# A block of attention, channel attention and two expert mixtures on eight cores: attention reordered around GpSimd's root, channel means on TensorE, a mixture's last sum ahead of wl pieces

## The chip, the cores and the metric

One Trainium2 chip, eight cores, one image per core (128 channels, 16 x 16 pixels). Each core runs the same program on its own image, and they exchange nothing. The metric is the device time in microseconds of the slowest core; lower is better. The engines of a core are TensorE (PE), VectorE (DVE), ScalarE (ACT), GpSimd (POOL) and SyncE (SP, which only issues DMAs here).

## The reference

For each image, in float32:

```python
x = x + conv_attention(ln_c(x))                 # deformable samples, 8 heads, 256 queries, 16 keys
t = tokens(x); t = t + experts0(ln_t(t)); x = image(t)
x = x + channel_attention(ln_c(x))
t = tokens(x); t = t + experts1(ln_t(t)); x = image(t)

def channel_attention(x):                       # x is 128 channels x 256 pixels
    d, e = max over pixels(x), mean over pixels(x)
    y = softmax(d[:, None] * d[None, :] + e[:, None] * e[None, :], axis=-1)
    f = alpha * (d @ y) + beta * (e @ y)
    return f broadcast over the pixels
def experts(x):                                 # 8 experts, top 2, all experts computed
    return sum over e of comb[:, e] * (gelu(x @ w1[e] + b1[e]) @ w2[e] + b2[e])
```

`conv_attention` makes q, derives 16 sampling positions per head from it (gelu, a small matrix, tanh), samples q bilinearly there, makes k and v from the samples, and does softmax attention of the 256 pixels over the 16 positions. The normalisations take mean and variance over the channels.

## The kernel before

**Stages.** The four stages follow one another: attention (`attention()` of every engine), the first mixture (`experts(0)`), the channel attention (`channels()`), the second mixture (`experts(1)`). Everything is written out by hand: each engine has its own instruction list, in order, and waits on semaphores. The tokens stand in two tiles of 128 (t = 0, 1).

**Weights.** The matmuls of the mixtures are made of three products, hi x hi, lo x hi and hi x lo. Each of 16 experts' weights (512 KB) comes in once as `raw` by SP (L303, a ring of six; a slot is reused once its wl pieces are made) and is split into `wh`, the rounded part, and `wl`, the rest. There are two pieces per expert, 32 in all (128 x 512). `wh` of experts 0 to 4 is made by ScalarE (L546, pieces 0 to 9), that of the others by a second, casting DMA that GpSimd issues (L906). `wl = raw - wh` is made by VectorE (L670, the pieces in `LO_DVE`: 0 to 4, 24, 25) or by GpSimd (L901, all others). The lists at L67 to L73 say how many pieces each engine makes at which point of its own order. In `experts(n)` GpSimd takes, for each expert, casts and pieces as `POOL_CASTS_WINDOW` and `POOL_LO_WINDOW` say, and then adds the expert's product to `acc` (L927).

**Normalisation.** `statistics` on VectorE (L677 for each tile, then L680 for each), GpSimd takes the inverse root (L911, `root(m)`), VectorE centres tile 1 (L685) and scales tile 0 (L687), ScalarE scales tile 1 (L540), and TensorE transposes both (L322, or L406 in `channels`).

**Attention.** Transposed tokens go through wq (L336) and once more transposed (L338, `qT`, copied by VectorE at L708). The offset matmul is L342, tanh L562, the distances L567 (four, ScalarE) and L714 to L722 (VectorE, to `smp`), the sampling matmul L350, the mask `msk` L726, `kvf` L729, k and v L357, their block forms L736 and L737 (`vbd_done`), the scores L363, the centred scores L747, the exponential L578, the division L755, the transposes of the attention L377, their copies `attT` L582 (ScalarE), and x1t L382. The first matmul of a mixture is L455.

**Between the mixtures.** GpSimd adds products 0 to 5 to `acc`, VectorE adds product 6 (L875) and product 7 (L879). TensorE makes the tokens of the sum directly (L393 from `acc`, L396 from the last product). After the normalisation TensorE transposes xn into two banks (L406). ScalarE takes the mean of one, VectorE the maximum of the other (L765). `de` (128 x 2) is transposed (L411), copied (L592), and its outer product with itself is the 128 x 128 score matrix (L415). `nmx` (L773) is its negated row maximum, L594 the exponential, then L775, L776 and the matmuls L420.

`keep_clock(n)` (L316) issues n idle matmuls on TensorE; `KEEP` says how many stand at each place. `link` makes VectorE wait for its own last instruction. `load_table` makes ScalarE load the table of a function.

## Time and profile before

| | us |
|---|---|
| median of 3 runs (lowest, highest) | 94.64 (94.29, 95.87) |
| the profiled execution | 94.71 |
| span of its slowest core (core 1) | 92.6 |
| busy on core 1: PE, DVE, ACT, POOL | 82.3, 61.3, 60.8, 49.8 |
| spans of cores 0 to 7 | 90.8, 92.6, 90.7, 92.5, 91.2, 90.4, 92.6, 90.9 |

The span runs from a core's first to its last instruction; what lies around it is in the device time. The page of the profile is that of core 1. Times in it count from the span's start. Busy time of PE includes the idle matmuls of `keep_clock`. An engine's instructions of one line that follow one another stand in one row with their count.

### The profile page before, as it was taken

To read this page: it belongs to the slowest core of one execution; us is meant where nothing else is said; L and a number is where in the kernel's file an instruction comes from. 1 tells how busy PE (TensorE), PEld (TensorE's weight loads), DVE (VectorE), ACT (ScalarE), POOL (GpSimd) and SP (SyncE) were. 2 spreads that over 40 slices of the span, in tenths; PEclk is the share of its full clock that TensorE was granted. 3 is DMA by queue.
4 is the path that set the end of the run, shared out by engine and by line. 5 is a ranking of instruction groups with operands and counts; after the bars stand their busy time and mean duration, and the time that the engine had idled before them with its cause. 6 is when DMAs were issued, how large, how long until landed. Compare 5 with 4: busy or idle time off the path is not lost.

```text
span 92.6 us, 1711 instructions; the slowest of 8 cores (90.4 to 92.6 us)
## 1 busy us (share of the span) xinstructions
PE 82.3 (89%) x560; PEld 66.8 (72%) x560; DVE 61.3 (66%) x171; ACT 60.8 (66%) x143; POOL 49.8 (54%) x58
## 2 busy tenths in 40 slices
PE   5938994698999999999999899589999999999960
PEld 2306650645399998999999754247997999999950
DVE  0053367984459844659997758565688579989780
ACT  2304499398459679999799313634997699687900
POOL 1030132920890979999999176297008989433300
PEclk9998599956999999999999999999999999999999
DMA  0989999999999999979993404300000000000001
GB/s 15 167 253 314 327 322 318 276 324 318 308 354 317 283 377 306 248 219 272 313 303 103 168 0 94 133 0 7 0 0 0 4 0 7 0 0 0 0 0 57
DMA packets 4616, 15.06 MB, mean 163 GB/s; under 512 B 512, under 2 KB 1152, under 8 KB 4608
## 3 DMA queue, kind: packets, MB, share of 16 engines
q1 hardware_dynamic: 2736, 8.78, 31.5%
q0 software_dynamic: 1584, 5.77, 20.2%
q10 hardware_dynamic: 288, 0.41, 2.2%
q8 instruction: 4, 0.07, 0.3%
q14 instruction: 4, 0.03, 0.1%
HBM read 14.83 MB, written 0.13 MB: 162 GB/s over the span
## 4 chain that ended last, share of the span: by engine, by line
PE 41%; POOL 22%; issue 14%; DVE 9%; ACT 7%; DMA 4%; POOLq 0%; DVEq 0%
POOL wl L901 16%; PE pH L316 5%; PE pY L425 5%; DMA xt_in<-in_xt 4%; PE pY L426 4%; PE pY L427 4%; PE pH L425 4%; PE pH L426 4%; PE pH L427 4%; POOL acc L927 3%; DVE wl L670 3%; ACT wh L546 2%; POOL rstd L911 2%; ACT L534 1%; PE pB L501 1%
## 5 line engine op out<-in xcount | busy, mean ns | idle before, releaser
L901 POOL TENSOR_TENSOR wl<-raw,wh 128x512 fp32r<-128x512 f32 x25 | 31.6, 1282 | 8.3 <-DVE comb L839 5.7
L614 ACT ACTIVATE pH<-pH,par 128x256 f32<-128x256 f32 x60 | 24.1, 451 | 3.5 <-PE pH L459 2.1
L851 DVE TENSOR_TENSOR hl<-pH,hh 128x512 fp32r<-128x512 f32 x30 | 20.4, 690 | 8.0 <-ACT hh L623 6.1
L316 PE MATMUL pH<-idle 128*128 128x512 bf16 x65 | 20.4, 452 | 0.9 <-DVE idle L881 0.9
L425 PE MATMUL pY<-hh,wh 128*128 128x256 f32 x64 | 18.8, 294 | 0.2
L426 PE MATMUL pY<-hh,wl 128*128 128x256 f32 x64 | 18.1, 283 | 0.0
L427 PE MATMUL pY<-hl,wh 128*128 128x256 f32 x64 | 18.1, 282 | 0.0
L425 PE MATMUL pH<-xh,wh 128*128 128x256 f32 x56 | 16.0, 286 | 0.0
L426 PE MATMUL pH<-xh,wl 128*128 128x256 f32 x56 | 15.8, 283 | 0.0
L427 PE MATMUL pH<-xl,wh 128*128 128x256 f32 x56 | 15.8, 282 | 0.0
L316 PEld LDWEIGHTS pH<-idle 128*128 128x128 bf16 x65 | 7.3, 115 | 8.6 <-issue 4.3
L623 ACT ACTIVATE hh<-pH 128x512 fp32r<-128x512 f32 x20 | 12.0, 599 | 1.7
L425 PEld LDWEIGHTS pY<-hh,wh 128*128 128x128 f32 x64 | 12.2, 191 | 0.7 <-issue 0.6
L426 PEld LDWEIGHTS pY<-hh,wl 128*128 128x128 f32 x64 | 12.2, 191 | 0.0
L427 PEld LDWEIGHTS pY<-hl,wh 128*128 128x128 f32 x64 | 12.2, 191 | 0.0
L426 PEld LDWEIGHTS pH<-xh,wl 128*128 128x128 f32 x56 | 10.7, 191 | 0.0
L427 PEld LDWEIGHTS pH<-xl,wh 128*128 128x128 f32 x56 | 10.7, 191 | 0.0
L425 PEld LDWEIGHTS pH<-xh,wh 128*128 128x128 f32 x56 | 10.7, 191 | 0.0
L927 POOL TENSOR_TENSOR acc<-acc,prod 128x256 f32<-128x256 f32 x10 | 7.4, 736 | 5.6 <-DVE prod L860 5.6
L906 POOL DMA_DIRECT2D wh<-in_weights x11 | 6.2, 574 | 7.7 <-DMA raw<-in_weights 5.4
L911 POOL TENSOR_TENSOR rstd<-mv,half 128x2 f32<-128x2 f32 x4 | 2.9, 714 | 12.3 <-DVE mv L680 12.1
L860 DVE SCALAR_TENSOR_TENSOR prod<-pY,par,cb 128x256 f32<-128x256 f32 x16 | 7.6, 477 | 0.8 <-ACT cb L608 0.7
(209 smaller groups left out, 120.2 us busy)
## 6 DMA issues: line engine op xcount, KB each, us to landing
raw<-in_weights SPq DMA_DIRECT2D x16, 512.0 KB, 7.2
wh<-in_weights POOLq DMA_DIRECT2D x11, 512.0 KB, 6.6
par<-in_params ACTq DMA_DIRECT2D x1, 249.5 KB, 7.2
par<-in_params ACTq DMA_DIRECT2D x1, 152.0 KB, 4.3
xt_in<-in_xt SPq DMA_DIRECT2D x1, 128.0 KB, 4.1
x_c<-in_x SPq DMA_DIRECT2D x1, 128.0 KB, 7.4
out<-x_moe SPq DMA_DIRECT2D x1, 128.0 KB, 1.7
```

Source lines behind the costliest of these rows:

```text
L316: mm(pH[1][:], idle[:].to_broadcast([P, P]), idle[:].to_broadcast([P, 4 * P]), start=True, stop=True)
L425: mm(bank, hi, mh, start=first, stop=False)
L426: mm(bank, lo, mh, start=False, stop=False)
L427: return mm(bank, hi, ml, start=False, stop=last)
L614: last = fn(one, one, ACT.Gelu, bias=col(f"b1_{n}")[:, t:t + 1])
L623: fn(ring(hh, K), unit_bank(u), ACT.Copy).then_inc(hi_act, 1)
L851: tt(ring(hl, K), unit, ring(hh, K).bitcast(F32), ALU.subtract).then_inc(lo_done, 1)
L860: stt(prod[:, e % 2], pY[e % 2][:, 0:PIX], col(f"b2_{n}")[:, e:e + 1], cb[:, e], ALU.add, ALU.mult)\
L901: tt(w_rows(wl, i), raw_rows(i), w_rows(wh, i).bitcast(F32), ALU.subtract).then_inc(w_lo["pool"], 1)
L906: nc.gpsimd.dma_start(flat(wh[e // E][:, e % E]), weights_in[e // E, e % E])\
L911: tt(rstd[:], mv[:, :, 1], half[:], ALU.pow).then_inc(root_done, 1)
L927: tt(acc[:], (resid[n] if e == 0 else acc)[:], prod[:, e % 2], ALU.add).then_inc(acc_done, 1)
```

## The change

- The start: SP waits for the tokens `xt_in` before it issues any weight load; ScalarE waits for them before it issues the second part of the parameters, and does so after its first table load. 12 idle matmuls instead of 10.
- Attention: the offset matmul comes ahead of the matmuls for `qT`. The copy of `qT` goes from VectorE to ScalarE, behind its four distances; two wh pieces follow it there, ahead of the load of the exponential's table. VectorE's pieces come down to 0 and 1 (one ahead of `msk`, one behind `kvf`). ScalarE makes no piece between `vo` and the exponential. The copy of the second `attT` goes to VectorE.
- GpSimd: a cast for experts 5 and 6 as their loads come, then it waits for `vbd_done`, makes two wl pieces, takes root(1), issues one cast, makes four pieces and issues four casts. In the first mixture its pieces are 2, 2, 2, 2, 1, 0; two follow after its last sum and ahead of root(2). In the second mixture they are 2, 2, 2, 2, 0, 0.
- `statistics`: each tile's aggregate directly behind its own statistic.
- Channels: one transpose for each tile instead of two. TensorE makes the mean over the pixels with a vector of 1/256, once as a column and once as a row repeated on all partitions, as soon as each tile is there. ScalarE copies the column and then the row multiplied by it (`mean_part`). TensorE transposes the maximum, broadcast to 128 columns; one VectorE operation multiplies it by the maximum and adds `mean_part`. Row maximum and exponential read the result from SBUF. VectorE's two pieces in this stage are gone, and `ade` is worked out behind `nmx`.

```diff
-LO_DVE = (0, 1, 2, 3, 4, 24, 25)
+LO_DVE = (0, 1)
-HI_PIECES = dict(samples=6, exp=1, x1t=3)
-LO_PIECES = dict(samples=2, kv=1, softmax=1, x1t=1, outer=2)
-POOL_CASTS_PACED = (2, 3, 4)
-POOL_CASTS_LATE = 4
-POOL_LO = dict(norm1=3, norm2=2, chexp=1, norm3=2)
-POOL_LO_WINDOW = ((2, 2, 2, 2, 1, 2), (2, 2, 2, 0, 0, 0))
+HI_PIECES = dict(dist=2, samples=4, x1t=4)
+LO_PIECES = dict(samples=1, kv=1)
+POOL_CASTS_PACED = (2, 3)
+POOL_CASTS_AFTER = 5
+POOL_LO = dict(softmax=2, norm1=4, acc=2, norm2=2, chexp=1, norm3=2)
+POOL_LO_WINDOW = ((2, 2, 2, 2, 1, 0), (2, 2, 2, 2, 0, 0))
-KEEP = dict(start=10, offsets=9, samples=4, softmax=6, norm=7, input=2, max=3, deT=2, outer=4, first=1, q=1)
+KEEP = dict(start=12, offsets=7, samples=4, kv=1, softmax=7, norm=7, input=2, outer=6, first=1, q=1)
...
             sp.dma_start(xt_in[:], xt).then_inc(xt_in_done, 16)
+            sp.wait_ge(xt_in_done, 16)
...
                 mm(pC[:, 0:PIX], col("wq"), xn_c[:], start=True, stop=True).then_inc(q_mm, 1)
-                for t in range(TT):
-                    last = mm(tile(pY[0], t), tile(xn_c, t), col("wq"), start=True, stop=True)
-                last.then_inc(qT_mm, 1)
                 pe.wait_ge(tm_done, 1)
                 mm(pA[:, 0:2 * GP], ones[:].to_broadcast([P, P]), tm[:].rearrange("p a g s -> p (a g s)"),
                    start=True, stop=True).then_inc(off_mm, 1)
+                for t in range(TT):
+                    last = mm(tile(pY[0], t), tile(xn_c, t), col("wq"), start=True, stop=True)
+                last.then_inc(qT_mm, 1)
...
                 for t in range(TT):
                     pe.wait_ge((xn0_done, xn1_done)[t], 3)
-                    for to in (pH[0], pB):
-                        transpose(tile(to, t), xn[:, t], ident).then_inc(xnc_mm, 1)
-                keep_clock(KEEP["max"])
+                    transpose(tile(pB, t), xn[:, t], ident).then_inc(xnc_mm, 1)
+                    mm(pH[0][:, P:P + 1], xn[:, t], per_pixel[:], start=t == 0, stop=t == TT - 1).then_inc(mean_mm, 1)
+                    mm(pH[2][:, 0:P], per_pixel[:].to_broadcast([P, P]), xn[:, t],
+                       start=t == 0, stop=t == TT - 1).then_inc(mean_row_mm, 1)
                 pe.wait_ge(max_done, 1)
-                pe.wait_ge(mean_done, 1)
-                transpose(pH[2][0:2, 0:P], de[:], ident).then_inc(deT_mm, 1)
-                keep_clock(KEEP["deT"])
-                pe.wait_ge(deT_sb, 1)
-                mm(pA[:, 0:P], deT[:], deT[:], start=True, stop=True).then_inc(outer_mm, 1)
+                transpose(pA[:, 0:P], de[:, 0:1].to_broadcast([P, P]), ident).then_inc(max_mm, 1)
                 keep_clock(KEEP["outer"])
...
+                act.wait_ge(qT_mm, 1)
+                fn(qT[:], pY[0][:, 0:PIX], ACT.Copy).then_inc(qT_done, 1)
+                weights_hi(HI_PIECES["dist"])
                 load_table(ACT.Exp)
                 weights_hi(HI_PIECES["samples"])
...
-                fn(junk[:], pH[0][:, 0:PIX], ACT.Copy, scale=1.0 / PIX, accum_out=de[:, 1:2]).then_inc(mean_done, 1)
-                act.wait_ge(deT_mm, 1)
-                fn(deT[:], pH[2][0:2, 0:P], ACT.Copy).then_inc(deT_sb, 1)
+                act.wait_ge(mean_mm, TT)
+                fn(de[:, 1:2], pH[0][:, P:P + 1], ACT.Copy).then_inc(mean_done, 1)
+                act.wait_ge(mean_done, 1)
+                act.wait_ge(mean_row_mm, TT)
+                fn(mean_part[:], pH[2][:, 0:P], ACT.Copy, scale=de[:, 1:2]).then_inc(mean_part_done, 1)
                 act.wait_ge(nmx_done, 1)
-                fn(chp[:], pA[:, 0:P], ACT.Exp, bias=nmx[:], accum_out=zs[:]).then_inc(chexp_done, 1)
+                fn(chp[:], scores_c[:], ACT.Exp, bias=nmx[:], accum_out=zs[:]).then_inc(chexp_done, 1)
...
             load_table(ACT.Gelu)
+            act.wait_ge(xt_in_done, 16)
+            act.dma_start(par[:, FIRST_PARAMS:NCOL], params[:, FIRST_PARAMS:NCOL]).then_inc(par_in, 16)
...
                     nc.vector.bn_stats(bns[:, m, t, 0:6], src[t]).then_inc(stats_done, 1)
-                dve.wait_ge(stats_done, (m + 1) * TT)
-                for t in range(TT):
+                    dve.wait_ge(stats_done, m * TT + t + 1)
                     last = nc.vector.bn_aggr(mv[:, t], bns[:, m, t])
...
                 red(de[:, 0:1], pB[:, 0:PIX], AX, ALU.max).then_inc(max_done, 1)
                 dve.wait_ge(max_done, 1)
-                dve.wait_ge(mean_done, 1)
+                dve.wait_ge(max_mm, 1)
+                dve.wait_ge(mean_part_done, 1)
+                link(stt(scores_c[:], pA[:, 0:P], de[:, 0:1], mean_part[:], ALU.mult, ALU.add))
+                red(nmx[:], scores_c[:], AX, ALU.max, negate=True).then_inc(nmx_done, 1)
                 link(ts(ade[:], de[:, 0:1], col("alpha"), None, ALU.mult))
                 link(stt(ade[:], de[:, 1:2], col("beta"), ade[:], ALU.mult, ALU.add))
-                weights_lo(LO_PIECES["outer"])
-                dve.wait_ge(outer_mm, 1)
-                red(nmx[:], pA[:, 0:P], AX, ALU.max, negate=True).then_inc(nmx_done, 1)
...
             for e in POOL_CASTS_PACED:
                 pool.wait_ge(*loaded(e))
                 weights_hi(1)
-            weights_hi(POOL_CASTS_LATE)
+            pool.wait_ge(vbd_done, 1)
+            weights_lo(POOL_LO["softmax"])
             root(1)
+            weights_hi(1)
             weights_lo(POOL_LO["norm1"])
+            weights_hi(POOL_CASTS_AFTER - 1)
             experts(0)
+            weights_lo(POOL_LO["acc"])
             root(2)
             weights_lo(POOL_LO["norm2"])
```

## Rows read from the trace of the kernel before

**Rows 1.** Head of the page: the slowest core and the range over cores.

```profile
span 92.6 us, 1711 instructions; the slowest of 8 cores (90.4 to 92.6 us)
```

**Rows 2.** Table of stretches, core 1: length, busy us (instructions) by engine, granted clock, DMA share, GB/s.

```profile
40.00:45.00 5.00, 5.00 (x45) 5.00 (x44) 4.12 (x8) 4.82 (x13) 4.98 (x6) 1.00 1.00 283
```

**Rows 3.** Timeline of core 1, attention: start us, us, engine, line, operation, count, [idle before].

```profile
0.93 4.41 PE L316 MATMUL pH<-idle 128*128 128x512 bf16 x10 [0.93 <-DVE idle L881]
...
4.99 0.48 DVE L677 BATCH_NORM_STATS2 bns<-xt_in 128x6 f32<-128x128 f32 x2 [3.87 <-DMA xt_in<-in_xt]
...
7.18 0.41 PE L322 MATMUL pH<-par,xn 128*128 128x128 f32 x2 [1.84 <-DVE xn L687]
...
8.83 0.43 DVE L705 TENSOR_TENSOR tm<-tg,off_mask 128x256 f32<-128x256 f32 x1 [1.52 <-ACT tg L558]
...
9.77 1.06 PE L342 MATMUL pA<-tm,ones 128*128 128x256 f32 x2
...
10.86 0.38 ACT L562 ACTIVATE th<-pA 128x256 f32<-128x256 f32 x1 [1.32 <-PE pA L342]
...
13.31 0.68 PE L350 MATMUL pH<-smp,qT 128*128 128x128 f32 x4
...
14.38 1.29 DVE L670 TENSOR_TENSOR wl<-raw,wh 128x512 fp32r<-128x512 f32 x2 [1.21 <-ACT wh L546]
...
15.59 0.28 DVE L726 TENSOR_TENSOR msk<-pH,par 128x128 f32<-128x128 f32 x1
...
25.66 0.39 PE L455 MATMUL pH<-xh,wh 128*128 128x256 f32 x1
```

**Rows 4.** Timeline of core 1, from the end of the first mixture to the second.

```profile
51.51 0.43 DVE L875 TENSOR_TENSOR acc<-acc,prod 128x256 f32<-128x256 f32 x1 [0.31 <-POOL acc L927]
...
52.60 0.39 PE L396 MATMUL pA<-par,prod 128*128 128x128 f32 x2
...
54.67 0.41 DVE L687 TENSOR_SCALAR xn<-pA,mv,rstd 128x128 f32<-128x128 f32 x1 [0.44 <-POOL rstd L911]
...
55.83 0.42 DVE L765 TENSOR_REDUCE de<-pB 128x1 f32<-128x256 f32 x1 [0.75 <-PE pB L406]
...
56.97 0.48 PE L415 MATMUL pA<-deT 2*128 2x128 f32 x2
...
58.67 0.37 ACT L594 ACTIVATE chp<-pA,nmx 128x128 f32<-128x128 f32 x1 [1.76 <-DVE nmx L773]
...
63.11 0.39 PE L455 MATMUL pH<-xh,wh 128*128 128x256 f32 x1
```

**Rows 5.** Timeline of core 5, VectorE, from the landing of the tokens.

```profile
3.30 0.49 DVE L677 BATCH_NORM_STATS2 bns<-xt_in 128x6 f32<-128x128 f32 x2 [2.19 <-DMA xt_in<-in_xt]
```

**Rows 6.** Timeline of core 7, TensorE and ScalarE, around the offset matmul.

```profile
8.10 0.70 PE L342 MATMUL pA<-tm,ones 128*128 128x256 f32 x2
...
8.83 0.38 ACT L562 ACTIVATE th<-pA 128x256 f32<-128x256 f32 x1 [0.71 <-PE pA L342]
```

**Rows 7.** Timeline of core 3, from the mask of the samples to the mixture.

```profile
16.04 0.28 DVE L726 TENSOR_TENSOR msk<-pH,par 128x128 f32<-128x128 f32 x1
...
19.63 0.50 ACT L578 ACTIVATE att<-att 128x128 f32<-128x128 f32 x2
...
20.77 0.49 DVE L755 TENSOR_TENSOR att<-att,rs 128x128 f32<-128x128 f32 x2
...
22.45 0.30 DVE L677 BATCH_NORM_STATS2 bns<-pB 128x6 f32<-128x128 f32 x1 [0.58 <-PE pB L382]
...
25.49 0.39 PE L455 MATMUL pH<-xh,wh 128*128 128x256 f32 x1
```

**Rows 8.** Timeline of core 1, GpSimd and VectorE, at the start of the first mixture.

```profile
24.23 3.74 POOL L901 TENSOR_TENSOR wl<-raw,wh 128x512 fp32r<-128x512 f32 x3
...
27.74 0.26 DVE L800 TENSOR_TENSOR shift<-top 128x2 f32<-128x2 f32 x1
```

**Rows 9.** Timeline of core 1, GpSimd, the cast that waits for the fourth load.

```profile
14.45 0.53 POOL L906 DMA_DIRECT2D wh<-in_weights  x1 [1.23 <-DMA raw<-in_weights]
```

More of the change, by code:

```diff
@@ L155, in metaformer @@
         ones = sb("ones", [P, 1])
+        per_pixel = sb("per_pixel", [P, 1])
         th = sb("th", [P, 2, GP])
@@ L169, in metaformer @@
         attT = sb("attT", [P, PIX])
-        junk = q
         xn_c = acc
@@ L175, in metaformer @@
         ade = sb("ade", [P, 1])
-        deT = sb("deT", [2, P])
+        mean_part = sb("mean_part", [P, P])
+        scores_c = sb("scores_c", [P, P])
         nmx = sb("nmx", [P, 1])
@@ L231, in metaformer @@
         exp_done, att_done, vo_mm, vo_sb = sem("exp_done"), sem("att_done"), sem("vo_mm"), sem("vo_sb")
-        attT_mm, attT_sb, xb_done, x1t_mm, x1c_mm = (sem("attT_mm"), sem("attT_sb"), sem("xb_done"), sem("x1t_mm"),
-                                                     sem("x1c_mm"))
+        attT_mm, attT0_sb, attT1_sb, xb_done = sem("attT_mm"), sem("attT0_sb"), sem("attT1_sb"), sem("xb_done")
+        x1t_mm, x1c_mm = sem("x1t_mm"), sem("x1c_mm")
         x2t_mm, xnc_mm, max_done, mean_done = sem("x2t_mm"), sem("xnc_mm"), sem("max_done"), sem("mean_done")
-        deT_mm, deT_sb, outer_mm, nmx_done, chexp_done = (sem("deT_mm"), sem("deT_sb"), sem("outer_mm"),
-                                                          sem("nmx_done"), sem("chexp_done"))
+        mean_mm, mean_row_mm, max_mm, mean_part_done = (sem("mean_mm"), sem("mean_row_mm"), sem("max_mm"),
+                                                        sem("mean_part_done"))
+        nmx_done, chexp_done = sem("nmx_done"), sem("chexp_done")
         wde_done, x3t_mm, f_mm = sem("wde_done"), sem("x3t_mm"), sem("f_mm")
@@ L336, in attention @@
                 mm(pC[:, 0:PIX], col("wq"), xn_c[:], start=True, stop=True).then_inc(q_mm, 1)
+                pe.wait_ge(tm_done, 1)
+                mm(pA[:, 0:2 * GP], ones[:].to_broadcast([P, P]), tm[:].rearrange("p a g s -> p (a g s)"),
+                   start=True, stop=True).then_inc(off_mm, 1)
                 for t in range(TT):
@@ L339, in attention @@
                 last.then_inc(qT_mm, 1)
-                pe.wait_ge(tm_done, 1)
-                mm(pA[:, 0:2 * GP], ones[:].to_broadcast([P, P]), tm[:].rearrange("p a g s -> p (a g s)"),
-                   start=True, stop=True).then_inc(off_mm, 1)
                 keep_clock(KEEP["offsets"])
@@ L358, in attention @@
                 mm(pA[:, POS:2 * POS], col("wv"), kvf[:], start=True, stop=True).then_inc(kv_mm, 1)
+                keep_clock(KEEP["kv"])
                 pe.wait_ge(q_sb, 1)
@@ L380, in attention @@
                 for t in range(TT):
-                    pe.wait_ge(attT_sb, t + 1)
+                    pe.wait_ge((attT0_sb, attT1_sb)[t], 1)
                     mm(x1t[t], tile(attT, t), vo[:], start=False, stop=True).then_inc(x1t_mm, 1)
@@ L573, in attention @@
                 fn(vo[:], pY[0][:, 0:P], ACT.Copy).then_inc(vo_sb, 1)
-                weights_hi(HI_PIECES["exp"])
                 for t in range(TT):
@@ L579, in attention @@
                 load_table(ACT.Gelu)
-                for t in range(TT):
-                    act.wait_ge(attT_mm, t + 1)
-                    fn(tile(attT, t), (pA, pH[0])[t][:, 0:P], ACT.Copy).then_inc(attT_sb, 1)
+                act.wait_ge(attT_mm, 1)
+                fn(tile(attT, 0), pA[:, 0:P], ACT.Copy).then_inc(attT0_sb, 1)
                 weights_hi(HI_PIECES["x1t"])
@@ L737, in attention @@
                 tt(vbd[:], spread(pA[:, POS:2 * POS], 1, HEADS), spread(group, 2, POS), ALU.mult).then_inc(vbd_done, 1)
-                weights_lo(LO_PIECES["softmax"])
                 dve.wait_ge(sim_mm, 1)
@@ L755, in attention @@
                     tt(heads(att, t), heads(att, t), spread(heads(rs, t), 2, POS), ALU.mult).then_inc(att_done, 1)
-                weights_lo(LO_PIECES["x1t"])
+                dve.wait_ge(attT_mm, 2)
+                nc.vector.tensor_copy(tile(attT, 1), pH[0][:, 0:P]).then_inc(attT1_sb, 1)
                 statistics(1, x1t)
@@ L763, in channels @@
                 normalise(2, x2t)
[L764 removed]
+                dve.wait_ge(xnc_mm, TT)
                 red(de[:, 0:1], pB[:, 0:PIX], AX, ALU.max).then_inc(max_done, 1)
                 dve.wait_ge(max_done, 1)
[L768 removed]
+                dve.wait_ge(max_mm, 1)
+                dve.wait_ge(mean_part_done, 1)
+                link(stt(scores_c[:], pA[:, 0:P], de[:, 0:1], mean_part[:], ALU.mult, ALU.add))
+                red(nmx[:], scores_c[:], AX, ALU.max, negate=True).then_inc(nmx_done, 1)
                 link(ts(ade[:], de[:, 0:1], col("alpha"), None, ALU.mult))
                 link(stt(ade[:], de[:, 1:2], col("beta"), ade[:], ALU.mult, ALU.add))
[L771 to L773 removed]
                 dve.wait_ge(chexp_done, 1)
@@ L882, in _ @@
             nc.vector.memset(ones[:], 1.0)
+            nc.vector.memset(per_pixel[:], 1.0 / PIX)
             attention()
```

5 lines of the change are left out of this document (removed).

## The prediction

> **What bounds the kernel now.** I read the page's head first: the slowest core spans 92.6 us and the fastest 90.4 [rows 1]. The profiled execution took 94.71, so 2.1 us lie outside the span; the median of the runs shown is 94.64, so a sum made against 94.71 needs no correction. Then the table of stretches: inside a mixture TensorE issues 45 matmuls in 5 us without a gap, at granted clock 1.00 [rows 2]. The two mixtures are bound by TensorE, and the change takes nothing from their matmuls. What can move is the attention (up to L455 at 25.66), the passage between the mixtures (L396 at 52.60 to L455 at 63.11, 10.51 us) and the hand-over into it [rows 3, 4].
>
> Next the timelines of several cores. The tokens reach VectorE at 4.99 on core 1 and at 3.30 on core 5, though both ask for them at the same point of the program [rows 3, 5]; this 1.7 is most of the 2.2 between the spans. On core 1 the idle matmuls end by 5.4, TensorE then waits for the first transposes at 7.18 [rows 3], and later runs at its half level for a while: from the offset matmul L342 to tanh L562 takes 1.09 there (9.77 to 10.86), 0.73 on core 7 (8.10 to 8.83) [rows 3, 6].
>
> **The change, part by part, as a clock of the slowest core.**
>
> *Start.* SP holds back all weights, and ScalarE the second half of the parameters, until the tokens are in. A landing that varied between 3.30 and 4.99 should come to 3.3 to 3.7 everywhere. From tokens to transposes takes 7.18 - 4.99 = 2.19, plus 0.1 (statistics, below): 5.6 to 6.1. But 12 idle matmuls instead of 10 stand ahead, 0.44 each (4.41 for ten): 0.93 + 12 x 0.43 = about 6.05 [rows 3]. I take 6.05, to which both come: 1.1 earlier than before. With no gap on TensorE here I take full clock for what follows.
>
> *Offsets.* The offset matmul goes ahead of the transposed q. It then waits only for tm (L705: 8.83 + 0.43 = 9.26, so 9.34, which is 2.16 after L322); I take 2.2. Tanh follows 0.73 later [rows 3, 6]. The copy of the transposed q goes to ScalarE, behind the four distances, and lies beside VectorE's work on the others: nothing; uncovered it would cost the 0.4 of such a copy.
>
> *Samples.* From tanh to L350 takes 2.45 and its four parts 0.7, so the mask L726 could start 3.15 after tanh. It started 4.73 after, because two wl pieces (1.29) stood in front, themselves waiting for a wh piece that ScalarE makes behind a table load [rows 3]. Now one piece stands there, and its wh comes ahead of the table load: estimated 2.3 after tanh, the wl piece done by 3.1. That saves 1.6, and nothing if the piece comes 1.6 late. The second piece lies beside the k and v matmuls, as one did before.
>
> *Softmax.* Mask to exponential took 3.59 on core 3; a wh piece goes from in front of the exponential, 0.12 by estimate: 3.47. Exponential to L677 stays 2.82, L677 to L455 3.04, plus 0.1 [rows 7]. ScalarE's copy of the second attT goes to VectorE; it lies beside TensorE's work on the first tile: nothing.
>
> *Statistics.* Each tile's aggregate now stands between the two statistics. Two statistics took 0.48 where one takes 0.30 [rows 3, 7], so an overlap of 0.12 is lost and an aggregate comes in between, with another taken off the end. I price 0.1 for each of the four normalisations; bounds 0 and 0.3.
>
> *GpSimd.* It now makes wl pieces (1.25 each: three in 3.74 [rows 8]) in new places, and this costs VectorE. L800 shows why: an operation on two elements, both inputs in SBUF, took 0.26 and ended at 28.00, right after GpSimd's run of pieces at 24.23 + 3.74 = 27.97 [rows 8]. VectorE waited for the running piece. *First place:* two pieces ahead of root(1), behind a cast that waits for the fourth weight load. That was issued at 14.45 [rows 9]; weights start later now, so I estimate 15.3, and pieces until 17.1 and 18.4. L755 falls due 1.14 after the exponential [rows 7], at 16.8, inside the first piece. Cost between 0.2 (to that piece's end) and 1.5 (to the second's); I take 0.45, nearer the first. *Second place:* four pieces where there were three, and one DMA issue later: from 0.85 before L455 to 4.2 after it, where the three ended 2.31 after. L800 comes 2.08 after L455 and is held until its piece ends at 2.9. Behind it stand ScalarE's tanh of the shift and the hl pieces that TensorE waits for: 0.85 lost, bounds 0 and 2.1 (held to the last piece). *Third:* two pieces between the last sum of the mixture on GpSimd and root(2). L875 stood 0.31 behind that sum [rows 4]; since the sum is now ahead of the pieces that goes (-0.25), but L875 has two SBUF inputs and a piece may hold it. I take +0.4, bounds -0.25 and 1.1.
>
> The Trainium skill (SBUF — State Buffer, section Who interferes with whom) says that a VectorE instruction with two SBUF inputs excludes a GpSimd instruction that reads SBUF, and that whichever issues second is blocked for the whole of the other. The row of L800 agrees; by that rule the pieces beside softmax and routing are not free, and without it these 1.7 us would be nothing.
>
> *Channels.* The old chain from L687 at 54.67 to the exponential at 58.67 is 4.00. The maximum ends at 56.25, the outer product at 57.45 [rows 4]; nmx could have ended by 57.8, so the two wl pieces in front of it cost 0.85. Between maximum and nmx stood a transpose, a copy and the outer product, 1.24; now a transpose (0.35 by estimate) and one VectorE operation for the scores (0.35): 0.5 less. Two more PE operations for each tile ahead of the maximum cost 0.05, two normalisations 0.2. The mean's copies lie beside the maximum's 0.42 and the transpose; if they came 0.2 later they would set the pace. The saving is 1.1 to 1.2, bounds 0.6 and 1.5: L396 to L455 takes 9.38.
>
> *Sum:* 6.05 + 2.2 + 0.73 + 3.15 + 3.47 + 2.82 + 0.45 + 3.14 = 22.0 for L455 (25.66 before). From it to L396 26.94 + 0.85 + 0.4 = 28.2: 50.2. Channels 9.38: 59.6. The rest as before, 92.6 - 63.11 = 29.5: span 89.1. With 2.1 outside: 91.2 us, 3.5 less than 94.71.
>
> **The rivals.** *The pieces fit beside VectorE.* Nothing is held: 1.7 to 1.9 less, 89.4 (89.0 to 90.2). For it: L800 waited only some 0.1, and [rows 8] show only one such wait. Against it: only its piece's last tenth was left then.
>
> *VectorE is held to the end of a whole run of pieces.* 1.05 more in softmax, 1.2 in routing, 0.7 at L875: 94.1 (92.8 to 94.7). The rows can't exclude it, since the wait seen fell in the last piece of a run.
>
> *The clock falls again.* TensorE idles about 1 us for the held L755; at the half level each microsecond at the start of the mixture costs 0.5, and the offset matmul showed 0.36 [rows 3, 6]. 1 to 2 more: 92.2 to 93.2.
>
> *GpSimd becomes the bound.* In a mixture it was already busy 4.98 of 5 us [rows 2]; four casts of 0.53 [rows 9] now come just ahead of its part there, so its pieces may be ready 2.1 later. TensorE stalls by what exceeds the margin, which is unshown: 0 to 2.1. This lies in the upper ends of the other cases.
>
> *Slower than before: root(1) is late.* It stands behind the fourth weight load, a cast and two pieces, 0.53 + 2.5. It falls due some 0.9 after L677, at 19.8, so for a fourth load after 16.8 each microsecond goes on the path. A shift of all loads by the 2.5 us for which SP waits would give 14.45 + 2.5 = 17.0, a cost of 0.2. To end above 94.7 the load must land after 20.3, 5.8 later than before: 95.5 us. Against it: tokens and parameters took a part of those first microseconds before as well.
>
> **How the numbers follow.** Forecast 0.45 (90.3 to 92.2), nothing held 0.22, held by runs 0.18, clock 0.10, root late 0.05. The range goes from 89.3 to 93.6: it leaves out part of the second case's lower half, the third's upper half and the last. Two per cent, about what can be told from no change, lies at 92.75. Faster by over 2%: the first two but for the GpSimd tail, half the clock case, a little of the third: 0.77. Within 2%: 0.20. Slower by over 2% (96.5): 0.03.
>
> **What would show it.** Tokens at VectorE by 3.7 on every core, and spans within 1 us of one another. L322 near 6.05. L726 3.15 after L562. L755 and L800 long, ending with a GpSimd piece, show the holding; 0.49 for both of L755 as before, and under 0.2 for L800, refute it. L455 near 22.0, L396 28.2 later, the next L455 9.4 after that. TensorE waiting for wl pieces, or a granted clock below 1 after 12 us, would make the time come out higher; a root on GpSimd that starts well over 0.1 after its mv speaks for the last rival.

## The result, and the profile after the change

| | before | after |
|---|---|---|
| median of 20 runs each on the same chip (lowest, highest) | 94.88 (93.75, 98.94) | 95.59 (94.42, 97.76) |
| ratio to before, 95% interval | | 1.0061 (1.0033 to 1.0089) |
| the profiled execution | 94.71 | 95.76 |
| spans of cores 0 to 7 | 90.8, 92.6, 90.7, 92.5, 91.2, 90.4, 92.6, 90.9 | 90.7, 92.9, 90.4, 92.4, 89.8, 93.7, 92.3, 91.9 |

The kernel became no faster, if anything 0.6% slower; the prediction of 91.2 us, and its range from 89.3 to 93.6, were wrong. In some executions the cores of one die run at a lower clock, whatever the kernel; the ratios leave these out, so that a median can stand above what its ratio says.

The spans now lie 3.9 us apart, where the prediction had them within 1 us. The page of the changed kernel is that of core 5. Its head, the busy time of each engine, and the granted clock in 40 slices of 2.34 us:

```profile
span 93.7 us, 1719 instructions; the slowest of 8 cores (89.8 to 93.7 us)
PE 81.4 (87%) x563; PEld 66.1 (71%) x563; DVE 61.7 (66%) x168; ACT 60.9 (65%) x142; POOL 56.0 (60%) x63
PEclk9999999997599999999999999999999999999999
```

GpSimd works 56.0 us (49.8 before), and the clock falls in two slices, from 21 to 26 us. The timeline of core 5 through the attention answers to [rows 3, 6, 7]:

```profile
6.09 0.41 PE L325 MATMUL pH<-par,xn 128*128 128x128 f32 x2 [0.29 <-DVE xn L690]
...
8.22 0.70 PE L342 MATMUL pA<-tm,ones 128*128 128x256 f32 x2 [0.39 <-DVE tm L708]
...
8.95 0.39 ACT L563 ACTIVATE th<-pA 128x256 f32<-128x256 f32 x1 [0.70 <-PE pA L342]
...
12.12 0.29 DVE L726 TENSOR_TENSOR msk<-pH,par 128x128 f32<-128x128 f32 x1 [0.21 <-PE pH L353]
...
16.04 1.15 ACT L547 ACTIVATE wh<-raw 128x512 fp32r<-128x512 f32 x2 [1.64 <-DMA raw<-in_weights]
...
17.25 0.50 ACT L581 ACTIVATE att<-att 128x128 f32<-128x128 f32 x2
...
17.62 0.53 POOL L907 DMA_DIRECT2D wh<-in_weights  x1 [0.58 <-DMA raw<-in_weights]
...
18.17 2.49 POOL L902 TENSOR_TENSOR wl<-raw,wh 128x512 fp32r<-128x512 f32 x2
...
18.39 2.62 DVE L754 TENSOR_TENSOR att<-att,rs 128x128 f32<-128x128 f32 x2
...
20.87 0.33 PE L382 MATMUL pA<-par,att 128*128 128x128 f32 x1 [3.94 <-DVE att L754]
...
22.15 0.30 DVE L681 BATCH_NORM_STATS2 bns<-pB 128x6 f32<-128x128 f32 x1 [0.43 <-PE pB L387]
...
22.91 3.06 PE L319 MATMUL pH<-idle 128*128 128x512 bf16 x7
...
26.66 0.39 PE L456 MATMUL pH<-xh,wh 128*128 128x256 f32 x1
```

To the mask all goes as the prediction said: L325 at 6.09 (6.05), mask 3.17 behind tanh (3.15). Then three things come. First, the exponential stands 5.13 behind the mask instead of 3.47, since ScalarE's two wh pieces at 16.04 waited 1.64 for a weight load. Second, the division L754 takes 2.62 instead of 0.49 and ends just behind GpSimd's two pieces (20.66). Third, TensorE has waited 3.94 for the division, which includes the 1.66 by which the exponential was late, and the seven idle matmuls that follow take 3.06, where they take 1.69 on core 4, whose L382 hardly waited (0.1). The table of stretches of core 5 has the clock (columns as in [rows 2]):

```profile
23.00:26.00 3.00, 3.00 (x10) 1.22 (x9) 0.85 (x3) 0.99 (x3) 2.81 (x4) 0.55 0.73 254
```

The granted clock of 0.55 is nearly the lower level (1.2 of 2.4 GHz). From the statistics to the first mixture matmul takes 4.51 (22.15 to 26.66), where 3.14 was forecast.

Core 5 again, later, from the hand-over on, which answers to [rows 4, 8]:

```profile
24.46 4.98 POOL L902 TENSOR_TENSOR wl<-raw,wh 128x512 fp32r<-128x512 f32 x4
...
28.71 0.76 DVE L800 TENSOR_TENSOR shift<-top 128x2 f32<-128x2 f32 x1
...
50.85 2.54 POOL L902 TENSOR_TENSOR wl<-raw,wh 128x512 fp32r<-128x512 f32 x2
...
52.60 1.06 DVE L875 TENSOR_TENSOR acc<-acc,prod 128x256 f32<-128x256 f32 x1
...
54.33 0.39 PE L401 MATMUL pA<-par,prod 128*128 128x128 f32 x2
...
56.51 0.41 DVE L690 TENSOR_SCALAR xn<-pA,mv,rstd 128x128 f32<-128x128 f32 x1 [0.44 <-POOL rstd L912]
...
57.90 0.42 DVE L765 TENSOR_REDUCE de<-pB 128x1 f32<-128x256 f32 x1 [0.98 <-PE pB L410]
...
58.91 0.35 DVE L769 SCALAR_TENSOR_TENSOR scores_c<-pA,de,mean_part 128x128 f32<-128x128 f32 x1 [0.58 <-ACT mean_part L595]
...
59.61 0.40 ACT L597 ACTIVATE chp<-scores_c,nmx 128x128 f32<-128x128 f32 x1 [0.84 <-DVE nmx L770]
...
64.26 0.39 PE L456 MATMUL pH<-xh,wh 128*128 128x256 f32 x1
```

On core 5 L456 is so late that L800 comes in the last of four pieces. Core 4, the fastest, shows what it costs where L456 is early (at 21.46):

```profile
20.63 5.00 POOL L902 TENSOR_TENSOR wl<-raw,wh 128x512 fp32r<-128x512 f32 x4
...
23.52 2.13 DVE L800 TENSOR_TENSOR shift<-top 128x2 f32<-128x2 f32 x1
...
26.81 0.36 PE L426 MATMUL pY<-hh,wh 128*128 128x256 f32 x1 [1.55 <-DVE hl L851]
```

L800 was issued in the third piece and ended with the fourth (25.63). TensorE waited 1.55, and L401 comes 29.06 behind L456 there (50.52), 27.67 on core 5, 26.94 before.

Against the forecast, core 5 lost 4.66 up to L456 (26.66 for 22.0), won 0.5 to L401 (27.67 for 28.2), and lost 0.55 in the channels (9.93 for 9.38); the rest (29.4) and the 2.1 outside the span came as forecast.

### The profile page after: what moved, and what is told of

It reads as the page before. It is cut to its first block, busy times and chain, and to the rows that moved or that the text cites. A ratio compares the mean times of both kernels' runs of the same rounds, so it can differ in the third digit from the quotient of the medians.

```text
span 93.7 us, 1719 instructions; the slowest of 8 cores (89.8 to 93.7 us)
## 1 busy us (share of the span) xinstructions
PE 81.4 (87%) x563; PEld 66.1 (71%) x563; DVE 61.7 (66%) x168; ACT 60.9 (65%) x142; POOL 56.0 (60%) x63
## 4 chain that ended last, share of the span: by engine, by line
PE 31%; POOL 26%; DMA 15%; issue 13%; DVE 6%; ACT 5%; SPq 1%; POOLq 0%; DVEq 0%; ACTq 0%
POOL wl L902 19%; DMA raw<-in_weights 12%; PE pY L426 5%; PE pY L428 4%; PE pY L427 4%; PE pH L426 4%; PE pH L427 4%; PE pH L428 4%; POOL wh L907 3%; DMA xt_in<-in_xt 3%; ACT wh L547 3%; DVE att L754 3%; POOL acc L928 3%; POOL rstd L912 2%; PE pB L502 1%
## 5 line engine op out<-in xcount | busy, mean ns | idle before, releaser
L902 POOL TENSOR_TENSOR wl<-raw,wh 128x512 fp32r<-128x512 f32 x30 | 37.8, 1283 | 7.5 <-DVE comb L839 5.7
L319 PE MATMUL pH<-idle 128*128 128x512 bf16 x64 | 19.5, 445 | 0.9 <-DVE idle L881 0.9
```

The lines of the kernel that those rows point to most:

```text
L319: mm(pH[1][:], idle[:].to_broadcast([P, P]), idle[:].to_broadcast([P, 4 * P]), start=True, stop=True)
L902: tt(w_rows(wl, i), raw_rows(i), w_rows(wh, i).bitcast(F32), ALU.subtract).then_inc(w_lo["pool"], 1)
```

## The experiments

The theory after this reading: VectorE is held by GpSimd's pieces to the end of a whole run of them, in softmax and in routing; how long depends on when the weight loads land; and the idle TensorE then loses its clock. Rivals: late loads cost in themselves, without any hold; or the parts that were meant to save (start, channels) don't.

**e1: the loads don't wait for the tokens** (the changed kernel otherwise).

```diff
-            sp.wait_ge(xt_in_done, 16)
...
+            act.dma_start(par[:, FIRST_PARAMS:NCOL], params[:, FIRST_PARAMS:NCOL]).then_inc(par_in, 16)
...
-            act.wait_ge(xt_in_done, 16)
-            act.dma_start(par[:, FIRST_PARAMS:NCOL], params[:, FIRST_PARAMS:NCOL]).then_inc(par_in, 16)
```

> The changed kernel, but SP issues the weight loads at once and ScalarE the second half of the parameters at once, as before the change; all else stays. Theory (late loads feed the stall: the wait for the tokens pushes the third and fourth load back by 1.5 to 3.5 us, GpSimd's two pieces slide under L754 and hold it): the fourth load is there by 14.7 on every core, the pieces end by 17.7, L754 is held for 1 us at most and the granted clock does not fall for it; the tokens land as late as 5.0 on an unlucky core, which costs up to 1.2 on the way to the exponential. In sum 94.0, 1.5 below the changed kernel. Rival (the wait is worth what it costs, the hold comes from the pieces alone): tokens 1.2 later and the hold still there, about 96.5.

Measured 93.16, ratio 0.984 (0.981 to 0.987). Tokens came at 3.72 to 4.37, later than in the changed kernel, and yet all spans were 90.2 to 90.9. GpSimd and the division on core 1:

```profile
14.88 2.49 POOL L900 TENSOR_TENSOR wl<-raw,wh 128x512 fp32r<-128x512 f32 x2
...
16.66 1.07 DVE L752 TENSOR_TENSOR att<-att,rs 128x128 f32<-128x128 f32 x2
```

The division falls due at the same time as in the changed kernel (16.66), but the pieces, 2.0 earlier, hold it by 0.6 instead of 2.5; no core loses its clock. Loads that don't wait for the tokens are worth 2 us here. e5 asks how much of that came through the hold and how much from the late loads in themselves.

**e2: the two pieces beside softmax back on VectorE**, one behind `vbd` and one behind the division, where it idles anyway. **e3: a shorter run behind root(1)**, two pieces instead of four. **e4: both.**

```diff
-LO_DVE = (0, 1)
-LO_PIECES = dict(samples=1, kv=1)
-POOL_LO = dict(softmax=2, norm1=4, acc=2, norm2=2, chexp=1, norm3=2)
+LO_DVE = (0, 1, 2, 3)
+LO_PIECES = dict(samples=1, kv=1, softmax=1, x1t=1)
+POOL_LO = dict(softmax=0, norm1=4, acc=2, norm2=2, chexp=1, norm3=2)
```

```diff
-POOL_LO = dict(softmax=2, norm1=4, acc=2, norm2=2, chexp=1, norm3=2)
-POOL_LO_WINDOW = ((2, 2, 2, 2, 1, 0), (2, 2, 2, 2, 0, 0))
+POOL_LO = dict(softmax=2, norm1=2, acc=2, norm2=2, chexp=1, norm3=2)
+POOL_LO_WINDOW = ((4, 2, 2, 2, 1, 0), (2, 2, 2, 2, 0, 0))
```

> The changed kernel, but pieces 2 and 3 of wl are made by VectorE, one ahead of the scores and one behind the division of the softmax, and GpSimd makes none ahead of root(1). Theory (L754 is held by GpSimd's pieces, TensorE then idles and its clock falls): L754 takes 0.49 for both tiles on every core, L456 comes at 21.7 to 22.3 unless a load is late, and no core has the half level around 23 to 26. But the four pieces behind root(1) now hold L800 by the full 2.1 us on every core, as on core 4 of the changed kernel (L800 2.13). In sum about 93.8. Rival (the loads are what is late, the hold only stands in their shadow): the slowest core still reaches L456 near 26 and the time stays at 95.5.

> The changed kernel, but GpSimd makes two pieces behind root(1) instead of four; the other two come in the first expert of its window, behind the routing. Theory (L800 is held to the end of the run of pieces): L800 takes 0.18 on every core, TensorE's waits for hl pieces go (0.3 to 0.4 on the late cores, 1.7 on the early ones). The slowest cores gain only 0.4 to 0.8: 95.0. Rival (TensorE waits for late wl pieces instead, since 6 and 7 are made later): TensorE waits for L902 in the first mixture and the time is 95.6 or more.

> Both of the last two edits together. Theory (two holds of VectorE by GpSimd's runs, the first with a fall of the clock behind it, make up nearly all that is missing from the forecast): L456 near 22.0, L800 0.18, the first mixture to L401 27.2, channels 9.9: slowest core about 90, time 92.2, some 3.4 below the changed kernel. Rival (late loads): the slowest core differs from run to run by the landing of the third load, and the time stays above 94.

Measured: e2 0.990 (0.986 to 0.994; median 97.06 over all its runs), e3 1.0095 (1.007 to 1.012; 95.58), e4 0.964 (0.959 to 0.970; 91.44). The two edits don't add: the second alone wins nothing, the first alone 1.6% on the changed kernel, both 4.2%. In e3 the division is held 1.4 to 2.7, as in the changed kernel, and L456 stays late, so there was little for L800 to lose. In e2 L456 comes on time and L800 is held 1.5 to 2.0 on every core. Each hold hid the other. e4, core 1:

```profile
17.14 0.49 DVE L755 TENSOR_TENSOR att<-att,rs 128x128 f32<-128x128 f32 x2
...
24.11 0.16 DVE L802 TENSOR_TENSOR shift<-top 128x2 f32<-128x2 f32 x1
```

GpSimd made two pieces there (21.18 to 23.69), which end before L802 falls due, and four more from 27.09, beside which VectorE's long operations (hl) have an input in PSUM; none of them is held. VectorE took the two pieces beside softmax. So the same 32 pieces are made, and what gives the gain back is that none of GpSimd's is under way when the division or L800 falls due. For the two pieces beside softmax, place and engine weren't changed apart from each other.

On core 7 of e3 the division was not even the second to start:

```profile
16.74 0.53 POOL L907 DMA_DIRECT2D wh<-in_weights  x1 [1.11 <-DMA raw<-in_weights]
16.98 3.15 DVE L754 TENSOR_TENSOR att<-att,rs 128x128 f32<-128x128 f32 x2
17.29 2.48 POOL L902 TENSOR_TENSOR wl<-raw,wh 128x512 fp32r<-128x512 f32 x2
```

Its first operation began 0.31 ahead of the first piece, while GpSimd still issued a DMA, and yet took 2.95 instead of 0.28, to the end of the run. (It is so on cores 1 and 3 of the changed kernel as well. Times on GpSimd are rough in a profile.) A DMA issue with no piece behind it holds nothing: on core 0 of e4 the division stood in one and took 0.49.

**e5: e4 with e1's edit.**

> e4_both with the loads asked for at once again: SP and ScalarE no longer wait for the tokens. In e1_loads_free this same edit took 2.6 us off the changed kernel. Theory: it did so because the fourth load came earlier and GpSimd's two pieces ended before the division; in e4_both those pieces aren't there, so the loads' time is worth nothing, and only the spread of the tokens is left (3.72 to 4.37 instead of 3.4 to 3.7). Expected 91.8 us (91.2 to 92.4), not faster than e4_both's 91.44. Rival: late loads cost in themselves, through ScalarE's wh pieces that stand ahead of the exponential; then 0.5 to 1 us less than e4_both, 90.7.

Measured 91.76, ratio 0.968 (0.958 to 0.977), where e4 has 0.964 (0.959 to 0.970). Taking the wait for the tokens away won 2 us in the changed kernel; once no piece stands beside softmax it wins nothing that can be told, though the intervals leave about 1 us either way. It is also a net of two things: in the profiled execution of e5 (93.37, more than the median) the tokens come at 3.37 to 4.81 (3.38 to 3.72 in e4), and what earlier loads give, later tokens can take. So the 2 us of e1 came in the main through the hold. That late loads cost nothing in themselves isn't shown: on core 5 of the changed kernel ScalarE waited 1.64 for one, and e11 below has a core where they cost with no piece beside softmax.

**e6: e4 without pieces between the last sum and root(2).**

```diff
-POOL_LO = dict(softmax=0, norm1=2, acc=2, norm2=2, chexp=1, norm3=2)
-POOL_LO_WINDOW = ((4, 2, 2, 2, 1, 0), (2, 2, 2, 2, 0, 0))
+POOL_LO = dict(softmax=0, norm1=2, acc=0, norm2=2, chexp=1, norm3=2)
+POOL_LO_WINDOW = ((4, 2, 2, 2, 1, 1), (2, 2, 2, 2, 1, 0))
```

> e4_both with the two GpSimd pieces between the mixture's last sum and root(2) moved (one into the last window of the first mixture, one later). In e4_both L875 takes 0.97 and L881 0.91, both beside these pieces; in the kernel before 0.43 each. Theory: the two-input operations on VectorE wait for a GpSimd piece, so both come to 0.43, the first matmul of the channels comes 0.5 earlier: 90.9 us (90.4 to 91.4). Rival: the piece that now stands ahead of the last sum makes that sum late instead, L875 waits for it by 0.3 to 1.2 and nothing or less is won: 91.4 to 92.2.

Measured 90.73, ratio 0.959 (0.951 to 0.968). Core 1:

```profile
48.13 0.42 DVE L877 TENSOR_TENSOR acc<-acc,prod 128x256 f32<-128x256 f32 x1 [0.63 <-POOL acc L930]
...
49.05 0.43 DVE L881 TENSOR_TENSOR x_moe<-acc,prod 128x256 f32<-128x256 f32 x1
```

Both sums are unheld, but L877 now waits 0.63 for GpSimd's sum, as the rival said: L401 comes 27.13 behind L456, in e4 27.12 (49.16 after 22.04). What was won lies behind L881, which took 0.91 in e4: L401 to the next L456 is 9.93 (10.16 in e4). Only the trace shows this gain; the intervals of the two times overlap.

**e8 and e9: one saving part alone, on the kernel before.** e8 has only the channels' part, e9 only the start. Their main lines:

```diff
-                    for to in (pH[0], pB):
-                        transpose(tile(to, t), xn[:, t], ident).then_inc(xnc_mm, 1)
+                    transpose(tile(pB, t), xn[:, t], ident).then_inc(xnc_mm, 1)
+                    mm(pH[0][:, P:P + 1], xn[:, t], per_pixel[:], start=t == 0, stop=t == TT - 1).then_inc(mean_mm, 1)
+                    mm(pH[2][:, 0:P], per_pixel[:].to_broadcast([P, P]), xn[:, t],
+                       start=t == 0, stop=t == TT - 1).then_inc(mean_row_mm, 1)
```

```diff
             sp.dma_start(xt_in[:], xt).then_inc(xt_in_done, 16)
+            sp.wait_ge(xt_in_done, 16)
```

> The kernel before with the part between the mixtures alone (one transpose for each tile, means by TensorE, scores by one VectorE operation, the two wl pieces of that stage on GpSimd); statistics, attention and start as before. By the prediction the part is worth 1.1 to 1.2, and 0.2 more without the new order of the statistics: 93.4 from 94.66. By the trace of the changed kernel, where the maximum came at 1.39 after L690 instead of 1.16 and the scores waited for mean_part, the chain from L690 to the exponential fell from 4.00 to 3.10: 0.9, but of this 0.2 to 0.3 is lost if the mean is the last to arrive; 93.9. A ratio of 0.988 speaks for the first, of 0.992 or more for the second.

> The kernel before with only the start changed: SP and ScalarE wait for the tokens, 12 idle matmuls. GpSimd has no piece ahead of root(1) here and one cast stands before it. By the prediction the tokens come by 3.3 to 3.8 on every core and L322 at 6.05, 1.1 earlier on the slowest cores, loads 0.9 later: 93.6. Rival: the later loads take it back, since ScalarE's wh pieces and the VectorE pieces made from them stand in front of the mask and the exponential: L322 1.1 earlier, yet L455 not earlier on some cores, 94.5 to 95.5.

e8: 94.09, ratio 0.993 (0.989 to 0.998). e9: 93.1, ratio 0.988 (0.979 to 0.998). Both parts save. e9 wins about what the prediction gave the start (1.1 us, with an interval of 1% either way); its latest L455 is at 24.05 (25.67 before). e8 wins less than forecast. Its chain on core 6:

```profile
55.00 0.41 DVE L686 TENSOR_SCALAR xn<-pA,mv,rstd 128x128 f32<-128x128 f32 x1 [0.44 <-POOL rstd L911]
...
56.38 0.42 DVE L764 TENSOR_REDUCE de<-pB 128x1 f32<-128x256 f32 x1 [0.98 <-PE pB L407]
...
57.39 0.35 DVE L768 SCALAR_TENSOR_TENSOR scores_c<-pA,de,mean_part 128x128 f32<-128x128 f32 x1 [0.58 <-ACT mean_part L591]
...
58.09 0.40 ACT L593 ACTIVATE chp<-scores_c,nmx 128x128 f32<-128x128 f32 x1 [0.84 <-DVE nmx L769]
```

3.09 instead of 4.00; the stretch from the last sum's matmul to the next mixture falls from 10.51 to 9.70. Two terms were too small: the maximum starts 1.38 behind the scaled tile instead of 1.16 [rows 4], for the mean's matmuls stand between the two transposes; and the scores start 0.59 behind the end of the maximum, where 0.35 was estimated for its transpose. They wait last for ScalarE's mean_part, but on core 5 of the changed kernel that ends only 0.08 behind the transpose (58.78 and 58.70), so both are later than estimated.

**e11 and e12: the statistics.** e11 is e6 with both statistics ahead of both aggregates again; e12 also has 10 idle matmuls at the start.

```diff
-                    dve.wait_ge(stats_done, m * TT + t + 1)
+                dve.wait_ge(stats_done, (m + 1) * TT)
+                for t in range(TT):
                     last = nc.vector.bn_aggr(mv[:, t], bns[:, m, t])
```

> e6_no_pieces_at_sum with both statistics ahead of both aggregates again, as before the change. Tokens to transposes took 2.33 in e6_no_pieces_at_sum where S came late enough (core 1: 3.71 to 6.04) and 2.19 before; L396 to the next L455 9.93 where e8_channels_alone, with the old order, took 9.70. Theory: the new order costs 0.13 at each of four normalisations, at the first only partly since the idle matmuls end at 6.0: 0.4 less, 90.3 us (90.1 to 90.5), and L396 to L455 9.70. Rival: the differences come from other parts of those kernels; then 90.6 to 90.8.

> e11_old_statistics with 10 idle matmuls at the start instead of 12. In e6_no_pieces_at_sum the transposes start at 6.03 on cores whose tokens come at 3.35 to 3.52, so the idle matmuls set it there. Theory: with tokens at 3.4 to 3.7 and 2.19 from there, L325 starts at 5.6 to 5.9: 0.15 to 0.3 less than e11_old_statistics, 90.1 us. Rival: TensorE then has a gap ahead of the transposes and runs at its lower clock for a while (L342 takes over 1 us instead of 0.70, as on core 1 before the change); on such cores 0.5 to 2 us more, 91 to 92.5.

Ratios 0.956 (0.950 to 0.963) and 0.957 (0.952 to 0.963). The intervals overlap that of e6, so a gain in the time isn't shown, but the trace shows the term: tokens to transposes 2.20 (2.33 in e6), L401 to the next L456 9.71 (9.93), over two normalisations: 0.11 to 0.13 each. Ten idle matmuls let L325 start at 5.56 to 5.91 (5.62 to 6.03 in e11), too little to be seen in the time, and don't cost the clock: L342 takes 0.70 on every core.

Core 5 of e11 answers the rival that late loads cost in themselves. Nothing stands beside softmax there, and the division takes 0.49:

```profile
15.60 1.15 ACT L547 ACTIVATE wh<-raw 128x512 fp32r<-128x512 f32 x2 [0.98 <-DMA raw<-in_weights]
...
18.30 0.33 PE L382 MATMUL pA<-par,att 128*128 128x128 f32 x1 [1.38 <-DVE att L756]
...
20.70 2.75 PE L319 MATMUL pH<-idle 128*128 128x512 bf16 x7
```

ScalarE's wh pieces wait 0.40 and 0.98 for loads, the exponential stands 4.69 behind the mask instead of 3.47, the idle matmuls take 2.75 instead of 1.69, and L456 comes at 24.14, on the other cores at 21.06 to 22.61. The span is 90.4, those of the others are 87.4 to 88.9. (This execution took 92.53, the median of e11 is 91.84. The waits for the loads and the late exponential lie ahead of the idle matmuls, so they don't come from the clock. Core 1 of e13 below shows the same: also without a piece beside softmax, ScalarE's pieces waited 3.14, L382 3.10, the idle matmuls took 3.18, and the span is 94.1, on the others 90.9 to 92.8.) So ScalarE's wh pieces ahead of the exponential are a second place where a late load costs, by itself.

**e7, e10, e13, e14: how long is VectorE held?** All are e2 (four pieces behind root(1)). e7 shifts the run by one piece, e10 puts a cast between the third and the fourth, e13 and e14 put two and four more casts ahead of the run. They have one profiled execution each (93.57, 94.55, 96.14 and 96.67 us), so only their traces are read.

```diff
-            weights_lo(POOL_LO["norm1"])
-            weights_hi(POOL_CASTS_AFTER - 1)
+            weights_lo(POOL_LO["norm1"] - 1)
+            weights_hi(1)
+            weights_lo(1)
+            weights_hi(POOL_CASTS_AFTER - 2)
```

```diff
             root(1)
-            weights_hi(1)
+            weights_hi(5)
             weights_lo(POOL_LO["norm1"])
-            weights_hi(POOL_CASTS_AFTER - 1)
```

> e2_pieces_on_dve with one of GpSimd's pieces (4) made ahead of root(1) and one fewer in the first window. The run of four behind root(1) is then pieces 5 to 8, so that its third and fourth piece belong to two experts (7 and 8) where they belonged to one (6 and 7). In e4_both VectorE got in between two pieces (17 and 18, two experts): L875 started 0.58 after the first and ended 0.29 after its end, and the second took 1.45 instead of 1.27. In e2_pieces_on_dve L800 was held from the third piece of the run to the end of the fourth, 2.09. Theory (a run is never left before its end, L875 an exception of another kind): L800 takes about 2.1 again. Rival (VectorE gets in where GpSimd goes to another expert, with waits of its own there): L800 ends with the third piece, 0.9 to 1.1. Also: one piece stands beside softmax here; the division comes at about 16.8 and should be held by one piece at most, 0 to 1.3.

> e2_pieces_on_dve with one of GpSimd's casts (a DMA issue of 0.5) put between the third and the fourth piece behind root(1). In e2_pieces_on_dve L800 was held 2.09 there, to the end of the fourth. Theory (VectorE is held until the run of pieces behind it is over): it gets in where the run is broken, so it ends with the third piece: 0.9 to 1.1. Rival (a cast of GpSimd's holds VectorE as a piece does, as the second instruction of L754 on core 3 of the changed kernel suggests, which stood beside both): it stays held to the end of the fourth piece, 2.6.

> e2_pieces_on_dve with three of GpSimd's casts ahead of the four pieces behind root(1) instead of one, so that the run starts some 1.1 later (about 21.8 where L800 falls due at 23.7) and L800 is issued in its second piece; in all runs so far that was the third (or the last). Theory A (VectorE is held to the end of the whole run): L800 ends with the fourth piece, at 26.8, and takes 3.1. Theory B (it is held for the piece in progress and the one behind it, as in e10_run_broken, where the fourth piece stood behind a cast and still held it): it ends with the third, at 25.6, and takes 1.8 to 2.0.

> e2_pieces_on_dve with all five casts ahead of the four pieces, so that the run starts at about 22.9 and L800, due at 23.7, is issued in its first piece. Theory A (whole run): it ends with the fourth piece, at 27.9, and takes 4.2. Theory B (the piece in progress and the next): it ends with the second, at 25.4, and takes 1.6 to 1.8. A release after the first piece (0.4 to 0.6), as L875 had in e4_both, would speak against both.

e7: L800 takes 2.12 or 2.13 on seven cores, 0.94 on the one where it comes in the last piece. The lone piece beside softmax holds the division by 0.9 to 1.4 on the four cores where its loads are late. So there is no gap between pieces of two experts. e13: 3.14 or 3.15 on seven cores (issued in the second piece), 1.86 on core 1 (in the third). e14: 4.18 to 4.21 on seven cores (in the first). Core 0 of e14:

```profile
22.79 5.01 POOL L904 TENSOR_TENSOR wl<-raw,wh 128x512 fp32r<-128x512 f32 x4
...
23.63 4.20 DVE L802 TENSOR_TENSOR shift<-top 128x2 f32<-128x2 f32 x1
```

It ended at 27.83, the run at 27.80: theory A, the whole run. Theory B (the piece in progress and the next) had 1.6 to 1.8 and falls. And e10, core 4:

```profile
20.89 3.75 POOL L904 TENSOR_TENSOR wl<-raw,wh 128x512 fp32r<-128x512 f32 x3
...
23.81 2.68 DVE L802 TENSOR_TENSOR shift<-top 128x2 f32<-128x2 f32 x1
...
24.59 0.57 POOL L909 DMA_DIRECT2D wh<-in_weights  x1
...
25.18 1.27 POOL L904 TENSOR_TENSOR wl<-raw,wh 128x512 fp32r<-128x512 f32 x1
```

The cast doesn't let VectorE in: L800 ended at 26.49, 0.04 behind the fourth piece, on all eight cores alike. That was the rival's 2.6. A cast with no piece behind it holds nothing: in e4 L802 took 0.16 at 24.11, beside four casts (23.64 to 25.81).

Two cases break the pattern. On core 4 of e14 L802 was let in behind the first piece, and two of the later two-input operations behind it waited in their turn:

```profile
24.07 0.58 DVE L802 TENSOR_TENSOR shift<-top 128x2 f32<-128x2 f32 x1
...
25.84 1.33 DVE L813 TENSOR_TENSOR is<-par,top_at 128x16 f32<-128x16 f32 x1
27.20 1.13 DVE L818 TENSOR_TENSOR both<-is 128x16 f32<-128x16 f32 x1
```

And in e3 and e4 the sum L875 (L877), issued in the first of two pieces, got in between them on every core (0.94 to 1.00). What decides this isn't settled.

## Why the prediction was wrong

**The step that failed** is the price of GpSimd's pieces beside VectorE. The prediction saw the mechanism in one row [rows 8], but that row showed a wait in the last piece of a run, where the end of a piece and the end of the run are one. It took 0.45 for the division and 0.85 for L800, both near the end of one piece. Measured: for the division 2.1 on core 5, 2.5 on core 1 and 2.6 on core 3, and for L800 2.0 on cores 0, 2 and 4. On cores 1 and 3 the division began 0.2 ahead of the first piece and was held all the same. The rival that VectorE is held to the end of a whole run was the right one (94.1, range 92.8 to 94.7); it had 0.18. It was right in the mechanism, not in the time: 95.59 lies outside its range too. It put the division's loss at 1.05 more than 0.45, for pieces that end at 18.4, and on core 5 they ended at 20.66, with the clock falling behind them. The other rivals fell: root(1) started 0.07 behind the aggregate that it reads (core 5), and TensorE waited for no piece of GpSimd in the first mixture.

**When the pieces start** was the second miss of the same term. The fourth load was estimated at 15.3; it let the cast start at 13.1 to 16.4 on seven cores and at 17.6 on core 5. Where it came at 13.1 (core 4), the pieces ended at 16.62, just ahead of the division at 16.64, which took 0.49. So the price was 0 to 2.6 by core, and the slowest core sets the time. e1 and e5 bear this out: without the token wait the changed kernel takes 2 us less, e4 nothing that can be told.

**The clock** is the next loss, behind the wait for the division. The prediction had it as a rival for about 1 us of idling. Where L382 waited 0.1, 0.4 or 1.2 us, the seven idle matmuls took 1.69; where it waited 1.98 to 3.94, they took 3.04 to 3.19 (five cores), and from the statistics to L456 passed 4.4 to 5.1 instead of 3.14 or 3.15 on the other three. Core 5: 1.37. On core 5 the wait was in part the late exponential's (1.66), so the clock isn't the hold's alone. Nor does the length of the wait alone decide. In e3, core 3 and then core 4:

```profile
19.19 0.33 PE L382 MATMUL pA<-par,att 128*128 128x128 f32 x1 [1.96 <-DVE att L754]
...
20.93 1.69 PE L319 MATMUL pH<-idle 128*128 128x512 bf16 x7
```

```profile
18.63 0.34 PE L382 MATMUL pA<-par,att 128*128 128x128 f32 x1 [1.54 <-DVE att L754]
...
20.45 3.19 PE L319 MATMUL pH<-idle 128*128 128x512 bf16 x7
```

The longer wait kept the full clock and the shorter one lost it (granted 0.50 from 21 to 23 us). In the runs on record it went either way behind waits at L382 of 1.38 to 1.96 and fell behind every one of 1.98 and more. What else decides stays open.

**The sum of core 5**, up to L456, against 22.0: mask to exponential +1.66 (ScalarE's pieces waited for a load, not foreseen in any case), division +1.63 net, clock +1.37: 26.66. In the mixture L800 was then nearly clear of its run (0.76), which gave 0.5 back.

**Right**: start (6.09 for 6.05; e9 alone wins 1.2%), offsets (2.13 for 2.2), tanh 0.73, mask (3.17 for 3.15, so the removed wl piece and the earlier wh did save 1.6), the copies moved between engines (nothing), the statistics (0.11 to 0.13 for 0.1 each), the tail and the 2.1 outside. The remaining attention without the holds gives L456 at 22.04 to 22.09 on core 1 of e4 and e6, where the sum had 22.0 with 0.45 of hold in it; so its other terms are together some 0.5 too small.

**Too high**: the channels' saving. Chain 4.00 to 3.09 alone and 3.10 within the change, forecast 2.67; with the statistics the stretch falls by 0.58, forecast 1.13. L875 was priced at +0.4; where L800 is not held (core 1: 26.41 to 53.59) the way to L401 is 27.18, so 0.24.

**Where the gain went**: the rest of the change is worth 3.6%, as e4 shows against the kernel before; the two new places of GpSimd's pieces cost 4.2% (1.006 to 0.964) and took all of it, with the loads' lateness deciding how much on which core. The Trainium skill (SBUF — State Buffer, section Who interferes with whom) has the second to issue blocked for the whole of the other's instruction; here it was blocked for up to four of them, and it is the measurement that decides.

## What to carry to other kernels

Before moving work to GpSimd, list the two-input SBUF operations of VectorE that fall due beside it, or up to 0.3 us ahead of it, and price each at the rest of the whole back-to-back run, through a DMA issue too, not at the rest of one instruction. Runs put where VectorE's long operations have a PSUM input held none of them (four pieces in e4; e4 and e6 are 3.6 and 4.1% below the kernel before). And a run that waits for a load moves with that load, so its price is that of the core whose load is latest. The same goes for ScalarE's pieces ahead of the exponential, which need no hold to cost. Then add what TensorE's clock may lose behind the wait: at waits of 1.4 to 2 us price both cases, above 2 us the loss (1.2 to 2.0 us here).

e4, e5, e6, e11 and e12 all beat both kernels. e11 and e12 have the lowest ratios (4.4 and 4.3% below the kernel before), but the intervals of e4, e6, e11 and e12 overlap, and their times don't tell them apart.
